# Gate with tokens on partitions, last two tiles singly, M and its diagonal products in halves: a Mamba-2 block between two ternary FFNs

### What is the reference?

```python
x = x + 0.5 * ffn(layernorm(x), w1, w2, w3)
x = x + mamba(layernorm(x), ...)
x = x + 0.5 * ffn(layernorm(x), w1, w2, w3)      # x: (2, 2048, 256) f32

def ffn(x, w1, w2, w3):                          # weights quantized to -1, 0, 1; 704 hidden
    return (sigmoid(x @ q(w1).T) * (x @ q(w2).T)) @ q(w3).T

def mamba(h, ...):                               # 512 channels, 64 heads of 8, state 128
    proj = h @ W_in * mup_vector                 # z 512, x 512, B 128, C 128, dt 64
    z, xBC, dt = split(proj)
    x, B, C = split(silu(conv4(xBC) + conv_b))   # causal, 4 taps
    dt = softplus(dt + dt_bias); dA = exp(-dt * exp(A_log))
    state_t = state_(t-1) * dA_t + (dt_t * x_t) outer B_t
    y_t = state_t . C_t + D * x_t
    g = y * silu(z)
    g = g * rsqrt(mean(g**2) + 1e-5) * norm_w
    return g @ W_out
```

### What was edited?

Names: `turn`, `out`, `diag`, `skipx`, `m`, `gate`, `ms`, `fin` are the steps of a tile in the order lists; F passes 4 and 5 are the second FFN.

- The gate z is made with tokens on partitions (tokens as weights, 512 channels wide); its mup factors are multiplied into W_in by GpSimd beforehand (`wimup`, with one more load).
- y stays in PSUM with tokens on partitions, where D*x is put first and the diagonal products are added; it is gated, its squares are summed by ScalarE's accumulator (`squares`), and only then is it turned (a transpose), copied to SBUF by ScalarE (`gt`) and multiplied with W_out. The four one-column products per tile are gone. The output has two banks in turn of tiles.
- M is computed in two halves of two blocks each, and the diagonal products in two halves too.
- The layernorm of pass 5 is done for its two tiles singly (passes F.5 and F.6 of the statistics), and each is turned (`tt`) and split on its own. The last step of its down product (64 rows of w3) takes the fp32 hidden values and an fp32 copy of these rows, with no split into high and low.
- The order lists of all engines are laid out anew. Only the end of TensorE's is shown.

```diff
...
-        c.3.2 c.3.3 c.3.4 X.2.0 decays.15 B.2.0 c.3.5 decays.16 decays.17 X.2.1 decays.18 z.3.0 decays.19 X.2.2
-        X.2.3 z.3.1 xt.0 ds.2.0 bg.0 xt.1 skipx.0 yst.0 yoff.0 z.3.2 xt.2 tds.0 bg.1 diag.0 yoff.1 yst.1 z.3.3
-        xt.3 tds.1 turn.0 bg.2 yst.2 diag.1 yoff.2 tds.2 skipx.1 turn.1 out.0 bg.3 diag.2 skipx.2 out.1 yoff.3
-        turn.2 yst.3 diag.3 out.2 T.4.0 T.4.1 skipx.3 turn.3 up.4.0 up.4.1 out.3 up.4.2 up.4.3 down.4.0 up.4.4
-        up.4.5 down.4.1 down.4.2 down.4.3 T.5.0 T.5.1 down.4.4 up.5.0 up.5.1 down.4.5 up.5.2 up.5.3 up.5.4
-        up.5.5 down.5.0 down.5.1 down.5.2 down.5.3 down.5.4 down.5.5
...
+        decays.13 decays.14 X.2.1 decays.15 X.2.2 c.3.5 z.3.0 X.2.3 B.2.0 z.3.1 ds.2.0 xt.0 skipx.0 decays.16
+        decays.17 bg.0 decays.18 decays.19 yst.0 z.3.2 xt.1 tds.0 yoff.0 xt.2 z.3.3 bg.1 diag.0.0 diag.0.1 yst.1
+        xt.3 tds.1 yoff.1 skipx.1 turn.0 bg.2 diag.1.0 diag.1.1 out.0 tds.2 turn.1 yst.2 yoff.2 skipx.2 diag.2.0
+        diag.2.1 out.1 yst.3 turn.2 bg.3 skipx.3 yoff.3 T.4.0 diag.3.0 diag.3.1 T.4.1 out.2 up.4.0 up.4.1 turn.3
+        up.4.2 out.3 tt.0 down.4.0 up.4.3 up.4.4 down.4.1 tt.1 down.4.2 up.4.5 up.5.0 up.5.1 down.4.3 up.5.2
+        down.4.4 up.5.3 up.5.4 down.4.5 down.5.0 down.5.1 up.5.5 down.5.2 down.5.3 down.5.4 down.5.5
...
-RETURNED = {("xt", 0): 3, ("diag", 0): 2, ("bg", 0): 4, ("tds", 0): 5}
+RETURNED = {("xt", 0): 3, ("skipx", 0): 2, ("bg", 0): 4, ("tds", 0): 5, ("out", 0): 7}
...
-        zs = sb("zs", [P, Q, UNIT])
+        zs = sb("zs", [P, TILES, D_SSM])
+        mupz = zs[:].rearrange("p t c -> p (t c)")[:, CH * HID:CH * HID + D_SSM]
...
-        XT, BG, OUT, YT = (YST, B0), YOFF, DS, B1
+        XT, BG, OUT, YT = (YST, B0), YOFF, (bank[7], DS), B1
...
+            if kind == "F" and n > SPLIT:
+                return OWN, range(HT + n - SPLIT - 1, HT + n - SPLIT)
...
+        def pe_down_last(pe):
+
+            f, m = SPLIT + HALVES - 1, CH - 1
+            pe.wait_ge(w3last_r, 1)
+            pe.wait_ge(hid_ready, CH * f + m + 1)
+            for i, t in enumerate(pass_tiles(f)[1]):
+                ins = nc.tensor.matmul(down_bank(f, t), hid[1][m % 2][0:LAST, i * P:(i + 1) * P], w3last[:],
+                                       start=False, stop=True, skip_group_check=True)
+            ins.then_inc(down_done, 1)
+
         def pe_down(pe, f, m):
+            if (f, m) == (SPLIT + HALVES - 1, CH - 1):
...
+        def turned_tile(i):
+            return bank[(0, 2)[i]][:, 0:HID].rearrange("p (k n) -> p k n", k=KH)
+
+        def pe_last_tile(pe, i):
+
+            pe.wait_ge(xn_ready["F"], SPLIT + i + 2)
+            pe.wait_ge(xdt_r, TILES)
+            for k in range(KH):
+                ins = nc.tensor.transpose(turned_tile(i)[:, k, :], xnF[:, HT + i, k * P:(k + 1) * P], identf[:])
+            ins.then_inc(tt_r, 1)
+
+        def act_split_last(act, i):
+            act.wait_ge(tt_r, i + 1)
+            nc.scalar.activation(xsplit[LAST_PASS][0][:, :, i * P:(i + 1) * P], turned_tile(i), ACT.Copy,
+                                 scale=XS).then_inc(xhi_ready, 1)
+
+        def dve_split_last(dve, i):
+            dve.wait_ge(xhi_ready, KH * LAST_PASS + i + 1)
+            high, low = [part[:, :, i * P:(i + 1) * P] for part in xsplit[LAST_PASS]]
+            nc.vector.scalar_tensor_tensor(out=low, in0=turned_tile(i), scalar=XS, in1=high, op0=ALU.mult,
+                                           op1=ALU.subtract).then_inc(xlo_last, 1)
+
         def act_split_x(act, f, k):
...
-                if k == "F" and u > SPLIT:
-                    pe.wait_ge(hid_ready, u * CH)
...
+            elif kind == "z":
+                xn_wait(pe, u)
+                for i, (k, jw, jx) in enumerate(PRODUCTS):
+                    ins = nc.tensor.matmul(dst[:], xnT[:, jx, k, n * P:(n + 1) * P], wi16[jw][:, k, 0:D_SSM],
...
+        def pool_wi_mup(pool):
+            pool.wait_ge(w_in_l, 32)
+            nc.gpsimd.tensor_tensor(wi[:, :, 0:D_SSM], wi[:, :, 0:D_SSM],
+                                    mupz.unsqueeze(1).broadcast_to([P, KH, D_SSM]), ALU.mult).then_inc(wimup_r, 1)
...
-        def pe_tile_diag(pe, t):
-
-            pe.wait_ge(m_r, t + 1)
+        def pe_tile_diag(pe, t, part):
+
+            pe.wait_ge(m_r, 2 * t + part + 1)
             pe.wait_ge(xb_r, t + 1)
-            if t > 0:
-                pe.wait_ge(y_r, t)
-            else:
-                bank_returned(pe, 2)
             for h in range(HQ):
-                for c in range(NB):
+                for c in range(part * NB // 2, (part + 1) * NB // 2):
                     dst = YIN[c * BLK:(c + 1) * BLK, :].rearrange("i (q h p) -> i q h p", q=Q, h=HQ)[:, :, h, :]
                     ins = nc.tensor.matmul(dst, M[:, :, c * HQ + h], XB[:, c, h, :],
-                                           start=True, stop=True, tile_position=(0, c * BLK))
+                                           start=False, stop=True, tile_position=(0, c * BLK),
+                                           skip_group_check=True)
             ins.then_inc(yin_r, 1)
 
         def pe_tile_skip(pe, t):
@@ -1116,32 +1181,33 @@
             else:
                 pe.wait_ge(dmat_r, 1)
                 pe.wait_ge(silu_l, conv_at(OWN, Q))
+                bank_returned(pe, 2)
+            for q in range(Q):
+                nc.tensor.matmul(YIN[:, q * P:(q + 1) * P], xc[:, q, t * P:(t + 1) * P], Dmat[:, q, :],
+                                 start=(q == 0), stop=False, skip_group_check=True)
+
+        def pe_tile_turn(pe, t):
+            pe.wait_ge(g_r, t + 1)
+            if t > 0:
+                pe.wait_ge(gT_r, t)
+            else:
                 pe.wait_ge(seg_read, SEGS)
             for q in range(Q):
-                nc.tensor.matmul(YT[:, q * P:(q + 1) * P], Dmat[:, q, :], xc[:, q, t * P:(t + 1) * P],
-                                 start=(q == 0), stop=False, skip_group_check=True)
-
-        def pe_tile_turn(pe, t):
-            pe.wait_ge(y_r, t + 1)
-            for q in range(Q):
-                ins = nc.tensor.matmul(YT[:, q * P:(q + 1) * P], yi[t][:, q * P:(q + 1) * P], identf[:],
-                                       start=False, stop=True, skip_group_check=True)
+                ins = nc.tensor.transpose(YT[:, q * P:(q + 1) * P], gy[t % 2][:, q * P:(q + 1) * P], identf[:])
             ins.then_inc(yT_r, 1)
 
...
         def pe_tile_out(pe, t):
             if t == 0:
+                bank_returned(pe, 7)
+                pe.wait_ge(setup, 2)
+            elif t == HT:
                 pe.wait_ge(st_r, TILES - 1)
-                pe.wait_ge(setup, 2)
             else:
                 pe.wait_ge(fin_r, t)
-            pe.wait_ge(g_r, t + 1)
+            pe.wait_ge(gT_r, t + 1)
             for q in range(Q):
-                nc.tensor.matmul(OUT[:, 0:HID], g[:, q, :], wo[:, q, :], start=(q == 0), stop=False,
-                                 skip_group_check=True)
-            pe.wait_ge(g2_r, t + 1)
-            for q in range(Q):
-                ins = nc.tensor.matmul(OUT[:, HID:HID + 1], g2[:, q, :], ones[:, 0:1], start=False, stop=(q == Q - 1),
-                                       skip_group_check=True)
+                ins = nc.tensor.matmul(OUT[t // HT][:, 0:HID], gT[:, q, :], wo[:, q, :], start=(q == 0),
+                                       stop=(q == Q - 1))
             ins.then_inc(out_r, 1)
...
+            nc.scalar.activation(squares, gy[t % 2], ACT.Square, accum_out=sumsq[:, t:t + 1]).then_inc(sq_r, 1)
+
+        def act_tile_gt(act, t):
+            act.wait_ge(yT_r, t + 1)
             if t > 0:
                 act.wait_ge(out_r, t)
-            nc.scalar.activation(g2[:], g[:], ACT.Square).then_inc(g2_r, 1)
+            nc.scalar.activation(gT[:].rearrange("p q n -> p (q n)"), YT[:], ACT.Copy).then_inc(gT_r, 1)
...
-        def dve_tile_m(dve, t):
+        def dve_tile_m(dve, t, part):
+
+            half = NB // 2
+            c0, cols = part * half, slice(part * half * HQ, (part + 1) * half * HQ)
             if t == 0:
                 dve.wait_ge(seg_read, SEGS)
                 front_wait(dve, ("ds", PRE - 1, 0))
             else:
-                dve.wait_ge(yin_r, t)
+                dve.wait_ge(yin_r, 2 * (t - 1) + part + 1)
             dve.wait_ge(gm_r, t + 1)
-            nc.vector.tensor_tensor(M[:].rearrange("p i (c h) -> p i c h", c=NB),
-                                    L[:, :, t, :].rearrange("p i (c h) -> p i c h", c=NB),
-                                    Gd[:].rearrange("p c i -> p i c").unsqueeze(3).broadcast_to([P, BLK, NB, HQ]),
-                                    ALU.mult).then_inc(m_r, 1)
+            nc.vector.tensor_tensor(M[:, :, cols].rearrange("p i (c h) -> p i c h", c=half),
+                                    L[:, :, t, cols].rearrange("p i (c h) -> p i c h", c=half),
+                                    Gd[:, c0:c0 + half].rearrange("p c i -> p i c").unsqueeze(3).broadcast_to(
```

(31 more changed lines are left out.)

### Where does the old version spend its time?

One profiled execution on the slowest core, in us unless ns is written; L12 is line 12 of the kernel. 1 busy time (PEld: TensorE's weight loads), 2 busy tenths in 40 slices (PEclk: granted clock), 3 DMA queues, 4 the chain that ended last, 5 costly groups with the idle time before them and its releaser, 6 DMA issues.

```text
span 241.5 us, 6219 instructions; the slowest of 8 cores (238.0 to 241.5 us)
## 1 busy us (share of the span) xinstructions
PE 203.0 (84%) x1937; PEld 129.9 (54%) x1937; DVE 175.8 (73%) x420; ACT 179.2 (74%) x351; POOL 152.3 (63%) x176
## 2 busy tenths in 40 slices
PE   0065899999999997979789967888999899899793
PEld 0053366575547465554374434355565588697472
DVE  0298844966789978797978999999689686644341
ACT  0463999999899777895979998897798648414551
POOL 6322497773996999794894043386898892404542
PEclk9999999999999999997999999999999999999998
DMA  5997510000000000000000000000000000000011
GB/s 120 294 298 230 100 5 0 0 3 0 3 3 0 0 3 1 1 4 0 0 4 0 1 0 4 0 0 3 0 4 4 3 3 3 4 3 0 4 45 43
DMA packets 9312, 7.20 MB, mean 30 GB/s; under 512 B 4736, under 2 KB 8512, under 8 KB 9280
## 3 DMA queue, kind: packets, MB, share of 16 engines
q1 hardware_dynamic: 9280, 6.81, 10.2%
HBM read 6.28 MB, written 0.52 MB: 28 GB/s over the span
## 4 chain that ended last, share of the span: by engine, by line
PE 53%; issue 13%; DVE 12%; ACT 11%; DMA 6%; SPq 2%; POOL 1%; DVEq 1%; ACTq 0%; POOLq 0%
PE bank L514 17%; PE bank L536 7%; PE bank L660 6%; DMA x<-x_in 6%; PE bank L1108 3%; PE bank L1139 3%; PE bank L642 3%; DVE xc_light L928 2%; PE bank L1081 2%; PE bank L1071 2%; PE bank L1127 2%; PE bank L1121 2%; PE bank L706 2%; ACT xn_mixer L481 1%; DVE statsF L444 1%
## 5 line engine op out<-in xcount | busy, mean ns | idle before, releaser
L514 PE MATMUL bank<-shared,w12T 128*128 128x512 f16 x176 | 40.9, 379 | 3.6 <-DVE shared L575 2.6
L660 PE MATMUL bank<-xnT,wi 128*128 128x512 f16 x150 | 37.1, 389 | 3.9 <-DVE M L963 1.4
L928 DVE SCALAR_TENSOR_TENSOR xc_light<-bank,cw,xc_light 128x509 f32<-128x509 f32 (+2 forms) x45 | 33.4, 743 | 1.0 <-issue 0.5
L614 POOL TENSOR_TENSOR shared<-shared 128x512 f16<-128x512 f32 (+1 forms) x24 | 27.9, 1170 | 9.4 <-ACT shared L608 9.4
L836 POOL TENSOR_TENSOR xc_light<-xc_light,g 128x512 f32<-128x512 f32 x15 | 19.2, 1288 | 17.1 <-ACT g L830 17.1
L514 PEld LDWEIGHTS bank<-shared,w12T 128*128 128x128 f16 x176 | 16.7, 98 | 22.8 <-issue 5.4
L660 PEld LDWEIGHTS bank<-xnT,wi 128*128 128x128 f16 x150 | 14.2, 100 | 22.0 <-issue 9.4
L599 DVE SCALAR_TENSOR_TENSOR shared<-bank,shared 128x512 f32<-128x512 f32 (+1 forms) x24 | 16.4, 684 | 11.5 <-ACT shared L590 8.3
L536 PE MATMUL bank<-w3T,shared 128*128 128x256 f16 (+1 forms) x192 | 23.6, 272 | 0.0
L1161 ACT ACTIVATE XB<-xdt 32x128 f32<-32x128 f32 x64 | 19.7, 307 | 2.5 <-PE bank L1108 1.7
L536 PEld LDWEIGHTS bank<-w3T,shared 128*128 128x128 f16 (+1 forms) x192 | 18.2, 97 | 4.9 <-issue 0.7
(11 more groups left out here) (194 smaller groups left out, 516.1 us busy)
## 6 DMA issues: line engine op xcount, KB each, us to landing
x<-x_in SPq DMA_DIRECT2D x4, 512.0 KB, 14.8
xc<-W_in_in SPq DMA_DIRECT2D x1, 1344.0 KB, 16.5
M<-w1T_in SPq DMA_DIRECT2D x1, 704.0 KB, 6.5
dec<-w2T_in SPq DMA_DIRECT2D x1, 704.0 KB, 10.3
xu<-w3T_in SPq DMA_DIRECT2D x1, 640.0 KB, 10.3
wo<-W_out_in SPq DMA_DIRECT2D x1, 512.0 KB, 5.6
out<-x SPq DMA_DIRECT2D x2, 256.0 KB, 2.2
xu<-w3T_in SPq DMA_DIRECT2D x1, 64.0 KB, 12.0
```

The source lines that it names most:

```text
L514: ins = nc.tensor.matmul(dst[0:n, :], w12T[:, k, col:col + n], xsplit[f][j][:, k, 0:pass_tokens(f)], start=(k == 0 and j == 0), stop=(k == ...
L614: nc.gpsimd.tensor_tensor(low, src, high, ALU.subtract).then_inc(hlo_ready, 1)
L660: ins = nc.tensor.matmul(dst[:], wi16[jw][:, k, col:col + P], xnT[:, jx, k, :], start=(i == 0), stop=(i == len(PRODUCTS) - 1))
L928: ins = nc.vector.scalar_tensor_tensor(out=dst[:, shift:], in0=src[:, 0:UNIT - shift], scalar=cw[:, n, tap:tap + 1], in1=dst[:, shift:], o ...
```

### How fast was the old version?

| what | value |
|---|---|
| time, median of 3 (lowest to highest) | 243.51 us (243.07 to 244.37) |
| the profiled execution's own time | 243.0 us |
| its span on the slowest core | 241.5 us (cores: 238.0 to 241.5) |
| busy: TensorE, VectorE, ScalarE, GpSimd | 203.0, 175.8, 179.2, 152.3 us |
| chain that ended last, share of TensorE | 53% |
| output product of one tile, 4 fp32 matmuls 128x128x256 (L1139) | 1.73 us in the chain |
| down product of one step, 4 fp16 matmuls 128x128x256 (L536) | 0.60 us in the chain |
| M for one tile on VectorE, 128x2048 f32 (L1206) | 2562 ns mean |
| pass of ScalarE over 128x512 f32 (L1178) | 637 ns mean |
| GpSimd over 128x512 f32 (L1230) | 1294 ns mean |

### What was expected?

TensorE was to bound the tile stage and a chain of latencies the end. Gains of 2.4 + 1.0 + 1.6 + 0.9 = 5.9 us, cut to 4.5 by the end's TensorE work and gaps, gave 239.0 us, range 235.0 to 243.0.

### Did it help?

Faster: a run takes 0.74% less time than it did.

| | before | after |
|---|---|---|
| time, median of 20 | 243.88 us | 242.02 us |
| ratio, 95% interval | | 0.9926 [0.9903, 0.995] |
| the profiled execution's own time | 243.0 us | 241.54 us |
| its span on the slowest core | 241.5 us | 240.0 us |

The ratios, and the medians of the experiments, leave out executions in a slower state of the chip: one of the 20 before (260.82 us), one of the 20 after (245.45) and one of the four of the first experiment (242.65).

The account below looks back on a forecast made before the run.

Parts of the forecast that it names:

- the one-column products: Tile stage: 0.81 us a tile leaves TensorE's path, three of them in the TensorE-bound stage, 2.4 us gained.
- the shorter way to the last norm: Last tile: one-column products, sum reading and power leave the path, about 1.6 us, against a 0.6 ScalarE copy: 1.0 net.
- the last tile's norm done alone: Before pass 5: half the statistics and applying, some turning and 0.4 of the second split go, 1.6 us gained.
- the shorter last down step: Kernel's end: 0.68 subtraction and 0.42 high copy go, fp32 products cost about 0.3 more; 0.9 us gained as forecast.
- the strongest way to the other side: Diagonal products over two column groups: halved overlap costs up to 1.8 us a tile, 7.3 in all, about 246.5; slower 0.11.
- One microsecond taken off for gaps in the new order: Anywhere in the kernel: the new order may open or close small gaps, so one microsecond less gain.
- The cap on this stretch: From 220 to 229 us: 9.00 us hold 6.82 of TensorE work, so only about 2 of 2.6 us can come out.

Follow-up runs that it names:

- the first experiment: The changed kernel with M and the diagonal products halved by heads, each half over all four groups, instead of by blocks: 239.78 us, 0.9853 of before.

### Why was the prediction wrong in size?

**The main cause.** The change cuts the diagonal products of a tile in two halves of two blocks each. The 64 products of a tile write to four groups of 32 output partitions, one for each block; before they went over the four in turn, now they alternate between two. That alone raised their time from 8.5 to 14.7 us over the four tiles, 6.2 us of TensorE in a stage where TensorE sets the pace (before, busy for about 29 of 31 us from the first to the last of these products). With the products back over four groups in one piece, and all else of the change kept, the kernel took 238.7 us (0.9794 of before, interval 0.9758 to 0.9829) instead of 242.0; in the old kernel, the pair order alone cost 3.8 us (1.0154, interval 1.0124 to 1.0183).

**The step that failed.** The prediction added up what goes from the path (the one-column products, the shorter way to the last norm, the last tile's norm done alone, the shorter last down step) and put the price of the two groups at nothing. It had named them, as the strongest way to the other side, at up to 1.8 us a tile and 7.3 in all, and gave slower a chance of only 0.11, without a reason for taking the mechanism as unlikely. The price was near: 1.55 us a tile. It was the likeliest case itself. The old trace showed that overlap carries these products: one record lasts 222 ns on average, yet 113 of them went by in 1.83 us, 16 ns each. It could not show how much of that hangs on the four groups: with one group at a time a record still goes by in 54 ns, so the groups are worth a factor of 3.2 of the 13. That needed a run.

**The other side's time was wrong too.** About 246.5 us was the forecast with 7.3 added (239.0 and 7.3 make 246.3), as if all of a slower TensorE went into the time. Of the 6.2 us that TensorE lost, about 3.3 came back when they were undone, and in the old kernel the pair order cost TensorE 6.1 us and the kernel 3.8. A reason is in the traces: at the end of or right behind fast diagonal products over four groups TensorE stands still, waiting for no engine, in two of the four tiles, and with two groups it does not. Before, these standstills made 1.3 to 1.9 us; with the groups undone, 1.3 and 1.1 us; in the changed kernel, at most 0.14 each. Besides, the second tile's products then wait 0.4 us for M. The slower order hid these standstills, and nothing in the prediction counted on that: to that extent it is luck that the change still came out faster and at 242.0 us inside the stated range.

**The remaining sum came out near, with other terms.** The forecast without the groups was a gain of 4.5 us; with the groups undone the measured gain is 5.0 us (243.7 to 238.7 us in the same comparison). That the two agree so well is partly luck, as the terms show:
- *One-column products, put at 2.4 us in the tile stage.* They are gone, and besides the four turns became transposes, at 0.44 instead of 0.89 to 1.09 us in the chain, which the prediction did not count. With the groups undone, TensorE's busy time from the first to the last diagonal product fell by 2.3 us (29.1 to 26.8), but its idle time rose by 1.8 (1.7 to 3.5), and the stretch shortened by only 0.5 (30.5 to 30.0): most of it was not kept there.
- *One microsecond taken off for gaps in the new order.* The new lists put the first turning of pass 4 ahead of the last tile's diagonal products, and there TensorE waits 1.3 us for ScalarE's norm, and 0.45 us before that for a copy that ScalarE makes. That is 1.8 us, in the changed kernel and with the groups undone alike. Up to the first diagonal product the new order took 0.8 us less (177.1 to 176.3), which is within the spread between cores with a steady clock (176.5 to 177.9 before).
- *The gated tile's way to the last norm, 1.0 us net, and the last tile alone, 1.6, capped with it at 2.* From the last output product to pass 5 it went from 9.6 to 5.4 us, 4.2 less. Only 1.2 of it is the single tiles' (putting the third tile's norm back behind the fourth's cost that much in the trace). Of the rest, 1.8 is the residual add of the last tile, which followed the output product by 1.9 us and now by 0.1. The cap on this stretch was wrong: it took TensorE's work there as given, but that fell from 7.5 to 4.4 us: the 0.8 of the one-column products is gone, and the new lists put part of pass 4's products ahead of the last output product or behind the first up products of pass 5.
- *That was given back in part:* from the first up product of pass 5 to the end it takes 0.5 us longer (12.9 to 13.4), although the last down step was shortened.
- *The last down step, 0.9 us.* Splitting it again lengthened the last stretch from 13.4 to 14.3 us: the term was right, though the kernel's time did not resolve it (238.7 us both ways). Its fp32 products took 1.07 us against 0.60 for the fp16 ones, 0.5 more where 0.3 had been put.

### What carries over to other kernels?

When small matmuls write to separate groups of 32 output partitions, count how many groups are at work at any time, not how many products there are. If a batch has to be cut to start earlier, cut it along the index that is the same for all groups (here the heads), not along the groups. A row whose mean duration times its count is many times its busy time says that overlap carries the stage: find out what in the loop's order gives it, by a run with the order changed, before moving the loop. And when a busy engine is slowed, look for standstills behind its fast stretches that are not waits for an engine: a slower order can hide them, and a faster one does not get rid of them.

### What did the runs show of the hardware?

- Fp32 products of 128 rows, 32 output and 32 moving columns: 107 ns each when all go to the same group of 32 output partitions, 57 when they alternate between two groups, 33 over four. One record's mean is 222 to 224 ns in all of them. Whether it is the array's columns or the output's partitions that a product holds, these runs do not tell apart. The Trainium skill, TensorEngine Tiling (Array Packing), section Tiling Modes, says that different tiles can do weight loads and matmuls in parallel, and its section Overview has up to 4 times for a dimension of 32; the runs agree with the first, and show 3.2 times between one group at a time and four in turn (27.4 to 8.5 us).
- In the second and the fourth tile TensorE stood still for 0.4 to 1.9 us at the end of or right behind 128 records of such products, where they went over four groups and were done in 2.1 us, on all eight cores and without a wait for any engine. Where the 128 records took 3.7 us (two groups) or 6.9 (one), it stood still there for at most 0.14. The cause was not tested; a transfer of 16384 bytes of instructions, 0.9 to 1.4 us long, began between 0.1 us before and 1.6 us after the start of those tiles' products.
- Turning a 128x512 fp32 tile by products with an identity took 0.89 to 1.09 us in the chain, and as a transpose 0.44, with half the records. The Trainium skill, TensorE: Matmul & The Clock Gate, section Terms, has a transpose mode that is 4 times as fast for fp32; the traces show 2.0 to 2.5 times.
- The granted clock fell from 1.00 to 0.50 (2.4 to 1.2 GHz) for short stretches in some cores, each following a stretch in which TensorE was not fully busy. That alone does not decide it: core 2 was busy for 13.99 of the same 18 us (100 to 118) as the slowest core, for 13.98, and its clock stayed at 1.00. After the change, slowest core (length, PE, PEld, DVE, ACT and POOL busy, then the mean granted clock):

```profile
100.00:118.00 18.00, 13.98 (x103) 8.48 (x100) 17.36 (x45) 15.95 (x29) 16.62 (x17) 1.00 0.01 2
118.00:126.00 8.00, 6.06 (x65) 5.22 (x62) 5.74 (x13) 4.69 (x10) 7.68 (x8) 0.79 0.01 3
130.00:139.00 9.00, 6.88 (x35) 3.00 (x33) 8.66 (x30) 7.70 (x18) 0.00 (x0) 1.00 0.00 1
139.00:146.00 7.00, 5.44 (x29) 3.14 (x30) 6.97 (x22) 5.41 (x10) 0.73 (x1) 0.76 0.01 4
```

In the profiled executions four cores of eight had such a fall before the change and six after it. The cores without one had a median span of 237.0 us after the change, the slowest core, with two, 240.0. How much of the kernel's time this costs was not isolated.
